# Two stacked LSTM layers with feed-forward parts on one core: half of layer 0's input products formed in the first two rounds and kept in SBUF, transposed inputs read from DRAM

## The chip, the cores and the metric

The kernel runs on one core of one Trainium2 chip. The metric is the device time of one execution in microseconds. Every view below is of one profiled execution of the kernel before the change, unless the text says otherwise. Line numbers (L463) are those of the kernel before.

## What is computed

There are 16 sequences of 128 tokens, and each token has 128 features. The reference, cut to what matters:

```python
def lstm(x, h0, Wx, Wh, b):                  # both layers, H = 128
    xW = einsum('ntd,dg->tng', x, Wx) + b    # input product, 4 gates of 128 columns
    def step(carry, xw_t):
        i, f, o, g = split(xw_t + prev_h @ Wh, 4)
        next_c = sigmoid(f) * prev_c + sigmoid(i) * tanh(g)
        next_h = sigmoid(o) * tanh(next_c)
    return all next_h, one after the other over the 128 tokens
x = x + L0_ffn(lstm(x, cond_1024, L0_cond_Wx, L0_cond_Wh, L0_cond_b))
x = x + L1_ffn(lstm(x, cond_1024, L1_cond_Wx, L1_cond_Wh, L1_cond_b))
```

`L0_ffn` picks one of 64 tiles per token by scores, evaluates a small spline with that tile's table and normalises. `L1_ffn` forms 64 sums, a 16-wide ReLU for each, and multiplies back to 128 features. The recurrence runs one token position at a time: this is a chain of 128 steps for each layer.

## The kernel before

**Tiling.** The 128 positions are cut into 16 chunks of 8 steps. One chunk holds 8 x 16 = 128 token rows. The kernel is written as 20 rounds (R0 to R19). Round n runs layer 0 on chunk n. Layer 1 starts at the second step of R2, and then follows layer 0 two chunks and one step behind. A round has 16 halves: an even half 2s belongs to step s of layer 0, an odd half 2s+1 to a step of layer 1. In R0 and R1 layer 0 runs alone, from the second step of R2 to R15 both layers run, and after R15 layer 1 is alone.

**One step.** TensorE adds the recurrent product to the PSUM bank `pre` (`h_part`, L487: 12 matmuls on the high half of h, then 8 on its low half). ScalarE takes tanh of the four gates (L688). VectorE mixes (L926) and forms the cell (L933), ScalarE takes the tanh of the cell (L692), and VectorE writes `h_high` (L939) and `h_now` (L944). GpSimd forms `h_low` (L392). Then the next step of that layer can start on TensorE.

**Input products.** Bank `pre[l][p]` holds the four gates of a whole chunk. ScalarE writes the bias into it (`set_bias`, L683, two gates each time), and TensorE adds x @ Wx, one gate per float32 matmul of 128 columns (`x_part`, L463). For layer 0 the x of the next chunk is transposed first (L584, `TURN_X_AT`), and ScalarE copies the result to SBUF (L724). The four products of layer 0 stand in halves 9 to 12 (`L0_X_AT`), those of layer 1 in halves 14, 15, 1 and 2.

**Order.** Nothing is scheduled by a program. Each engine's order is written out by hand, in tables of (half, place) pairs. An engine does its instructions strictly in that order, and waits by semaphores. So whatever stands behind a waiting instruction on its engine waits too. The feed-forward work of the chunks before fills the gaps (`fill` on each engine).

**Start.** SyncE issues 40 loads one after another (L315 to L352) before it comes to its loop. VectorE prepares the split weights and tables in pieces between the first steps (`set_up`). ScalarE scales layer 1's weights at halves 3, 5, 7 and 9 of R0 (`prepare_lstm1`), and GpSimd does two subtractions for them behind halves 7 and 11 (L402, L404). TensorE transposes the raw signatures behind the first step (L558), which waits for nine loads (`w_ffn0`).

Of the kernel before, what the change touches and what calls it, by code (L numbers as in the profile page):

```python
# [7 lines left out]
ALU = mybir.AluOpType  # L8
# [7 lines left out]
STEPS = 8  # L16
# [26 lines left out]
LAG1 = 1  # L43

# [12 lines left out]
L0_X_AT = [9, 10, 11, 12]  # L57
# [67 lines left out]
def build(nc, io, out):  # L125
    with ExitStack() as ctx:
# [18 lines left out]
        bias_rows = sb("bias_rows", [8, D])  # L145
# [5 lines left out]
        cond = sb("cond", [B, D])  # L151
        raw = sb("raw", [NT, D])
# [39 lines left out]
        x_t = [sb(f"x_t{p}", [D, TOK]) for p in range(2)]  # L192
# [64 lines left out]
        turned0 = sem("turned0")  # L257
# [5 lines left out]
        bias_ready, comp_b_ready = sem("bias_ready"), sem("comp_b_ready")  # L263
        bias_set, bank_open = [sem(f"bias_set{l}") for l in range(2)], sem("bank_open")
# [9 lines left out]
        xt_ps_ready, xt_ready, x_beta_ready = sem("xt_ps_ready"), sem("xt_ready"), sem("x_beta_ready")  # L274
# [39 lines left out]
        def _(sp):  # L314
            sp.dma_start(wh[0][:, :], io["L0_cond_Wh"]).then_inc(w_lstm0, 16)  # L315
            sp.dma_start(x_tok[0][:, :], x_dram[0]).then_inc(x_loaded[0], 16)
            sp.dma_start(cond[:, :], io["cond_1024"]).then_inc(w_cond, 16)
            sp.dma_start(x_tok[1][:, :], x_dram[1]).then_inc(x_loaded[1], 16)
# [3 lines left out]
            sp.dma_start(raw[:, :], io["L0_ffn_signatures_raw"]).then_inc(w_ffn0, 16)  # L322
# [48 lines left out]
        def _(pool):  # L371
# [66 lines left out]
        def _(pe):  # L438

            pe.wait_ge(ident_ready, 1)  # L440
            pe.wait_ge(w_bias0, 32)
            pe.transpose(ps_d[:, 0:8], bias_rows[:, :], ident[0:8, 0:8]).then_inc(turned0, 1)
# [9 lines left out]
            for l, p in BANKS:  # L452
                open_bank(l, p)
            pe.wait_ge(x_loaded[0], 16)
            pe.transpose(turn_ps, x_tok[0][:, :], ident[:, :]).then_inc(xt_ps_ready, 1)
            pe.wait_ge(w_cond, 16)
            pe.transpose(ps_c[:, 0:B], cond[:, :], ident[0:B, 0:B]).then_inc(turned0, 1)

            def x_part(l, p, src, q):
# [3 lines left out]
                pe.matmul(bank, wx[l][:, g * D:(g + 1) * D], src[:, :], start=False, stop=False, skip_group_check=True)  # L463
# [72 lines left out]

            def fill(r, half):
                p = r.parity
                c0, cx, c1, c2 = r - 1, r - 2, r - 3, r - 4
                prepare = r.k is not None or r.n < CHUNKS - 1  # L540
# [15 lines left out]
                if half == 1 and r.first:  # L556
                    pe.wait_ge(w_ffn0, 144)
                    pe.transpose(ps_d[:, 0:NT], raw[:, :], ident[0:NT, 0:NT]).then_inc(turned0, 1)  # L558
                for c, at, bank in ((c0, half, 1 - p), (cx, half + 2 * STEPS, p)):

                    if c.real and at in L1_X_AT:
# [6 lines left out]
                        x_part(1, bank, x1_t, q)  # L568
# [6 lines left out]
                if half == TURN_X_AT and prepare:  # L575

                    pe.wait_ge(x_loaded[1 - p], r.pairs(16, 16 + 16 * p))
                    if cx.real:
                        pe.wait_ge(x1t_ready, cx.count(1, 1))
                    elif r.first:  # L580
# [556 lines left out]
```

## Time and profile before

| | |
|---|---|
| median of 3 runs | 339.64 us (339.47 to 339.69) |
| the profiled execution | 339.49 us |
| its span in the trace | 337.7 us, so 1.8 us lie around it |
| TensorE matmul busy | 288.2 us (85%), 5739 matmuls |
| TensorE weight loads busy | 259.8 us |
| VectorE busy | 261.6 us (77%) |
| ScalarE busy | 207.3 us (61%) |
| GpSimd busy | 87.9 us (26%) |

All engines have their work interleaved step by step, and matmul busy time includes pipelining, so a share of 85% doesn't say by itself that TensorE sets the pace. What ends last has to be read stage by stage.

### The profile page before, as it was taken

The numbers are of one execution on the slowest core, as the hardware profiler recorded it, in microseconds if no ns is written. First come the engines' busy times: TensorE is split into PE (matmuls) and PEld (weight loads), VectorE is DVE, ScalarE is ACT, GpSimd is POOL, SyncE is SP. The second block draws the span as 40 slices with busy tenths as digits, with TensorE's granted clock in tenths as the row PEclk, the third lists the DMA queues.
The fourth block names the chain that finished last, engine by engine and source line by source line (L and its number), as shares of the span: only waits on it lengthen the run. The fifth ranks groups of instructions, "written<-read, shape, count | busy, mean of one in ns | idle before, by whom it ended". The sixth has DMA issues, their size and how long they took to land.

```text
span 337.7 us, 14758 instructions
## 1 busy us (share of the span) xinstructions
PE 288.2 (85%) x5739; PEld 259.8 (77%) x5739; DVE 261.6 (77%) x1677; ACT 207.3 (61%) x858; POOL 87.9 (26%) x352
## 2 busy tenths in 40 slices
PE   4454789999999999999999999999999998857441
PEld 4343678889898989898989898989989897745330
DVE  3478668788888889898988888888888888866353
ACT  3333345577767677677777676767677766654434
POOL 2031223232322323232323232323323322221110
DMA  3310000000000000000000000000000000000000
GB/s 89 92 18 12 2 11 2 10 5 10 3 20 2 18 5 18 2 15 8 2 21 2 19 3 17 6 17 3 19 3 20 12 3 10 2 12 2 8 2 17
DMA packets 8259, 4.58 MB, mean 14 GB/s; under 512 B 2977, under 2 KB 7676, under 8 KB 8188
## 3 DMA queue, kind: packets, MB, share of 16 engines
q1 hardware_dynamic: 8028, 3.36, 3.8%
q8 instruction: 45, 0.74, 0.9%
q10 hardware_dynamic: 160, 0.27, 0.3%
q14 instruction: 26, 0.21, 0.2%
HBM read 2.57 MB, written 1.05 MB: 11 GB/s over the span
## 4 chain that ended last, share of the span: by engine, by line
PE 68%; DVE 16%; ACT 8%; issue 3%; SPq 2%; DMA 1%; ACTq 0%; DVEq 0%
PE pre L487 37%; PE pre L463 20%; PE ps_d L572 4%; DVE mixed L926 4%; ACT gates L688 4%; ACT cell_tanh L692 3%; DVE h_high L939 3%; DVE gates L933 2%; DVE inner L1030 2%; PE ps_b L624 2%; PE ps_a L502 2%; PE ps_c L520 1%; PE ps_d L514 1%; DMA gamma<-in_L_ffn_norm_gamma 1%; ACT relus L700 1%
## 5 line engine op out<-in xcount | busy, mean ns | idle before, releaser
L487 PEld LDWEIGHTS pre<-h_high,whb 128*128 128x128 bf16 x3048 | 122.9, 108 | 50.2 <-DVE h_high L939 43.2
L487 PE MATMUL pre<-h_high,whb 128*128 128x16 f16 x3048 | 128.5, 177 | 27.2 <-DVE h_high L939 26.7
L392 POOL TENSOR_TENSOR h_low<-h_now,h_high 128x16 f16<-128x16 f32 x256 | 59.3, 232 | 235.7 <-DVE h_now L944 235.7
L463 PE MATMUL pre<-x_t,wx 128*128 128x128 f32 x256 | 96.4, 487 | 0.9 <-ACT wx L658 0.6
L487 PE MATMUL pre<-h_low,whb 128*128 128x16 f16 x2032 | 95.2, 176 | 0.0
L692 ACT ACTIVATE cell_tanh<-gates 128x16 f32<-128x16 f32 x256 | 55.3, 216 | 62.6 <-DVE gates L933 51.6
L688 ACT ACTIVATE gates<-pre 128x64 f32<-128x64 f32 x256 | 57.2, 223 | 51.0 <-PE pre L487 43.4
L487 PEld LDWEIGHTS pre<-h_low,whb 128*128 128x128 bf16 x2032 | 76.0, 105 | 0.5
L926 DVE SCALAR_TENSOR_TENSOR mixed<-gates 128x48 f32<-128x48 f32 x256 | 53.9, 210 | 26.7 <-ACT gates L688 23.4
L939 DVE TENSOR_TENSOR h_high<-mixed,cell_tanh 128x16 f16<-128x16 f32 x256 | 44.9, 175 | 29.2 <-ACT cell_tanh L692 20.1
L463 PEld LDWEIGHTS pre<-x_t,wx 128*128 128x128 f32 x256 | 63.8, 313 | 1.3 <-ACT wx L658 0.7
L700 ACT ACTIVATE relus<-s,kb,kw 128x128 f32<-128x128 f32 x128 | 61.1, 483 | 0.0
L933 DVE SCALAR_TENSOR_TENSOR gates<-mixed 128x16 f32<-128x16 f32 x256 | 46.7, 182 | 5.7
L944 DVE TENSOR_TENSOR h_now<-mixed,cell_tanh 128x16 f32<-128x16 f32 x256 | 43.2, 169 | 0.0
L1030 DVE SCALAR_TENSOR_TENSOR inner<-relus,kw,inner 128x128 f32<-128x128 f32 x112 | 38.9, 347 | 1.3
L683 ACT ACTIVATE pre<-bias_q 128x256 f32<-128x256 f32 x62 | 23.7, 382 | 0.0
L572 PE MATMUL ps_d<-wout,inner 128*128 128x128 f32 x32 | 12.7, 501 | 9.6 <-DVE inner L1030 8.5
L572 PEld LDWEIGHTS ps_d<-wout,inner 128*128 128x128 f32 x32 | 8.0, 311 | 11.3 <-DVE inner L1030 11.2
L416 POOL TENSOR_TENSOR rstd<-var_eps,minus_half 128x1 f32<-128x1 f32 x16 | 10.4, 649 | 1.3
L514 PE MATMUL ps_d<-h_high,win2b 128*128 128x128 f16 x48 | 7.8, 300 | 0.4 <-DVE o_tok L1079 0.4
L520 PE MATMUL ps_c<-tableb,one_hot_t 128*128 128x193 bf16 x32 | 7.8, 346 | 0.4 <-ACT one_hot_t L730 0.4
L624 PE MATMUL ps_b<-ident,x_tok 128*128 128x128 f32 x16 | 7.6, 475 | 0.4 <-DVE x_tok L1064 0.4
(158 smaller groups left out, 275.2 us busy)
## 6 DMA issues: line engine op xcount, KB each, us to landing
x_tok<-in_x SPq DMA_DIRECT2D x16, 64.0 KB
out_x<-o_tok SPq DMA_DIRECT2D x16, 64.0 KB
wh<-in_L_cond_Wh SPq DMA_DIRECT2D x2, 256.0 KB, 3.2
wx<-in_L_cond_Wx ACTq DMA_DIRECT2D x1, 256.0 KB, 3.7
wx<-in_L_cond_Wx SPq DMA_DIRECT2D x1, 256.0 KB, 4.0
beta<-in_L_ffn_norm_beta SPq DMA_DIRECT2D x1, 64.0 KB, 3.1
gamma<-in_L_ffn_norm_gamma SPq DMA_DIRECT2D x1, 64.0 KB, 3.6
table<-in_L_ffn_directions SPq DMA_DIRECT2D x2, 32.0 KB, 2.5
```

The lines of the kernel that those rows point to most:

```text
L392: nc.gpsimd.tensor_tensor(h_low[l][p][:, now], h_now[l][:, :], h_high[l][p][:, now], ALU.subtract).then_inc(part_ready[l][1], 1)
L463: pe.matmul(bank, wx[l][:, g * D:(g + 1) * D], src[:, :], start=False, stop=False, skip_group_check=True)
L487: mm = pe.matmul(pre[l][p][:, q, s], whb[l][:, wp, g * D:(g + 1) * D], h_part_of(l, was, part, before), start=False, stop=True, skip_group ...
L572: pe.matmul(ps_d[:, 0:D], inner[:, :], wout2[:, :], start=True, stop=False, skip_group_check=True)
L688: nc.scalar.activation(gates[l][:, IFO:IFO + 4], pre[l][c.parity][:, :, s], ACT.Tanh).then_inc(gates_ready[l], 1)
L692: nc.scalar.activation(cell_tanh[l][:, :], gates[l][:, CELL], ACT.Tanh, scale=0.5).then_inc(tanh_ready[l], 1)
L700: nc.scalar.activation(relus[:, j, :], s1[:, :], ACT.Relu, bias=kb1[:, j:j + 1], scale=kw1[:, j:j + 1]).then_inc(relus_ready, 1)
L926: nc.vector.scalar_tensor_tensor(out=mixed[l][:, :], in0=gates[l][:, IFO:IFO + 3], scalar=1.0, in1=gates[l][:, OPEN:CELL + 1:4], op0=ALU.a ...
L933: nc.vector.scalar_tensor_tensor(out=gates[l][:, CELL], in0=mixed[l][:, 2], scalar=0.5, in1=mixed[l][:, 1], op0=ALU.mult, op1=ALU.add).the ...
L939: nc.vector.tensor_tensor(h_high[l][c.parity][:, s * B:(s + 1) * B], mixed[l][:, 0], cell_tanh[l][:, :], ALU.mult).then_inc(part_ready[l][ ...
L944: nc.vector.tensor_tensor(h_now[l][:, :], mixed[l][:, 0], cell_tanh[l][:, :], ALU.mult).then_inc(h_ready[l], 1)
L1030: nc.vector.scalar_tensor_tensor(out=inner[:, :], in0=relus[:, j, :], scalar=kw2[:, j:j + 1], in1=inner[:, :], op0=ALU.mult, op1=ALU.add). ...
```

## The change

Layer 0's input products of gates 0 and 1 for chunks 2 to 15 are formed in R0 and R1. They are made for two chunks at a time: 14 units, each one matmul of 256 columns into the spare bank `pre[1][1]` (`early_part`). ScalarE copies each with its bias to `x_pre` in SBUF (`keep_early`). Later, ScalarE writes them from `x_pre` into the bank, in the place of the bias (`set_early`). TensorE adds only gates 2 and 3 in the rounds, in halves 10 and 12. x, the biases, the initial state and the signatures come from DRAM already transposed, laid out so ahead of the launch, so the transposes L442, L455, L457, L558 and L584 and the ScalarE copies L656 and L724 are gone. The transposed x is loaded whole, in six pieces (`x_t_loaded`). The work on layer 1's weights stands four halves later.

```diff
+EARLY_FROM, EARLY_GATES, GROUP = 2, 2, 2
+EARLY_UNITS = (CHUNKS - EARLY_FROM) // GROUP * EARLY_GATES
+EARLY_AT = [(0, s) for s in (0, 1, 2, 3, 6, 7)] + [(1, s) for s in range(STEPS)]
...
-L0_X_AT = [9, 10, 11, 12]
+FIRST_X_AT, L0_X_AT = [8, 9, 10, 11], [10, 12]
...
             sp.dma_start(wh[0][:, :], io["L0_cond_Wh"]).then_inc(w_lstm0, 16)
-            sp.dma_start(x_tok[0][:, :], x_dram[0]).then_inc(x_loaded[0], 16)
-            sp.dma_start(cond[:, :], io["cond_1024"]).then_inc(w_cond, 16)
-            sp.dma_start(x_tok[1][:, :], x_dram[1]).then_inc(x_loaded[1], 16)
+            sp.dma_start(x_t[:, 0], io["x_turned"][:, 0]).then_inc(x_t_loaded[0], 16)
+            sp.dma_start(cond[:, :], io["cond_turned"]).then_inc(w_cond, 16)
+            sp.dma_start(x_t[:, 1:4], io["x_turned"][:, 1:4]).then_inc(x_t_loaded[1], 16)
...
+            sp.dma_start(x_tok[0][:, :], x_dram[0]).then_inc(x_loaded[0], 16)
             sp.dma_start(wh[1][:, :], io["L1_cond_Wh"]).then_inc(w_lstm1, 16)
             sp.dma_start(wx[1][:, :], io["L1_cond_Wx"]).then_inc(w_lstm1, 16)
 
+            sp.dma_start(x_t[:, 4:7], io["x_turned"][:, 4:7]).then_inc(x_t_loaded[2], 16)
...
             sp.dma_start(kb2[0:M, :], column("L1_ffn_b2")).then_inc(w_ffn1, 16)
 
+            sp.dma_start(x_t[:, 7:10], io["x_turned"][:, 7:10]).then_inc(x_t_loaded[3], 16)
+            sp.dma_start(x_tok[1][:, :], x_dram[1]).then_inc(x_loaded[1], 16)
+            sp.dma_start(x_t[:, 10:13], io["x_turned"][:, 10:13]).then_inc(x_t_loaded[4], 16)
+            sp.dma_start(x_t[:, 13:], io["x_turned"][:, 13:]).then_inc(x_t_loaded[5], 16)
...
-                if r.first and (half, after) in ((7, 1), (11, 1)):
...
+                if r.first and (half, after) in ((11, 1), (15, 1)):
...
-            for l, p in BANKS:
+            for l, p in BANKS[:3]:
                 open_bank(l, p)
...
+            def early_part(unit):
+
+                m, q = unit // EARLY_GATES, unit % EARLY_GATES
+                g, at = GATE[q], slice(EARLY_FROM + GROUP * m, EARLY_FROM + GROUP * (m + 1))
+                if unit:
+                    pe.wait_ge(x_pre_ready, unit)
+                if q == 0:
+                    pe.wait_ge(x_t_loaded[1 + (at.stop - 2) // 3], 16)
+                pe.matmul(pre[1][1][:, 0:GROUP].rearrange("d q s b -> d (q s b)"), wx[0][:, g * D:(g + 1) * D],
+                          x_t[:, at].rearrange("d c t -> d (c t)"), start=True, stop=True,
+                          skip_group_check=True).then_inc(x_pre_ps_ready, 1)
...
+                if half % 2 == 0 and (r.n, half // 2) in EARLY_AT:
+                    early_part(EARLY_AT.index((r.n, half // 2)))
+                if (r.n, half) == (2, 0):
+                    pe.wait_ge(x_pre_ready, EARLY_UNITS)
+                    open_bank(1, 1)
...
-                if half == 1 and r.first:
-                    pe.wait_ge(w_ffn0, 144)
-                    pe.transpose(ps_d[:, 0:NT], raw[:, :], ident[0:NT, 0:NT]).then_inc(turned0, 1)
...
-                    pe.transpose(turn_ps, x_tok[1 - p][:, :], ident[:, :]).then_inc(xt_ps_ready, 1)
...
             def prepare_lstm1(half):
-                if half == 3:
+                if half == 7:
...
+            def keep_early(unit):
+
+                m, q = unit // EARLY_GATES, unit % EARLY_GATES
+                act.wait_ge(x_pre_ps_ready, unit + 1)
+                nc.scalar.activation(x_pre[:, GROUP * m:GROUP * (m + 1), q],
+                                     pre[1][1][:, 0:GROUP].rearrange("d q s b -> d (q s b)"), ACT.Identity,
+                                     bias=bias_q[:, 0, q:q + 1]).then_inc(x_pre_ready, 1)
```

SyncE, the end of the loads of the start. Before, the loop with `x_tok` follows the last load of the weights (`kb`):

```order
L348 DMA kb<-in_L_ffn_b 64x8
L349 DMA kw<-in_L_ffn_W 64x8
L350 DMA wout<-in_L_ffn_Wout 64x128
L352 DMA kb<-in_L_ffn_b 64x1 [waits kb2_clear]
L360 DMA x_tok<-in_x 128x1x128 [waits xt_ps_ready,x_beta_ready] x5
```

And in the changed kernel at the same place:

```order
L353 DMA kb<-in_L_ffn_b 64x8
L354 DMA kw<-in_L_ffn_W 64x8
L355 DMA wout<-in_L_ffn_Wout 64x128
L357 DMA kb<-in_L_ffn_b 64x1 [waits kb2_clear]
L359 DMA x_t<-in_x_turned 128x384
L360 DMA x_tok<-in_x 128x1x128
L361 DMA x_t<-in_x_turned 128x384
L362 DMA x_t<-in_x_turned 128x384
L369 DMA x_tok<-in_x 128x1x128 [waits x_beta_ready] x5
```

The piece of x with chunks 7 to 9 (the first `x_t` row here, `x_t_loaded3`) stands behind all loads of the feed-forward weights.

TensorE, R0, from the products behind step 5 of layer 0 to step 7. Before:

```order
L463 MATMUL pre_1<-x_t,wx 128x128 x2
L487 MATMUL pre_0<-h_high_0,whb 128x16 [waits part0_ready0]
L487 MATMUL pre_0<-h_high_0,whb 128x16 x11
L487 MATMUL pre_0<-h_low_0,whb 128x16 [waits part1_ready0]
L487 MATMUL pre_0<-h_low_0,whb 128x16 x7
L463 MATMUL pre_1<-x_t,wx 128x128
L487 MATMUL pre_0<-h_high_0,whb 128x16 [waits part0_ready0]
```

In the changed kernel:

```order
L465 MATMUL pre_1<-x_t,wx 128x128 x2
L489 MATMUL pre_0<-h_high_0,whb 128x16 [waits part0_ready0]
L489 MATMUL pre_0<-h_high_0,whb 128x16 x11
L489 MATMUL pre_0<-h_low_0,whb 128x16 [waits part1_ready0]
L489 MATMUL pre_0<-h_low_0,whb 128x16 x7
L547 MATMUL pre_1<-x_t,wx 128x256 [waits x_t_loaded3,x_pre_ready]
L489 MATMUL pre_0<-h_high_0,whb 128x16 [waits part0_ready0]
```

Behind step 6 (the four h rows) stands unit 4 of the early products, with a wait for chunks 7 to 9 of x, ahead of step 7.

TensorE, R1, around step 4 of layer 0. Before:

```order
L487 MATMUL pre_1<-h_low_1,whb 128x16 [waits part1_ready0]
L487 MATMUL pre_1<-h_low_1,whb 128x16 x7
L520 MATMUL ps_c<-tableb,one_hot_t 128x193 [waits one_hot_t_ready,table_ready]
L520 MATMUL ps_c<-tableb,one_hot_t 128x193
L463 MATMUL pre_0<-x_t,wx 128x128 [waits bias_set0,xt_ready]
```

In the changed kernel:

```order
L489 MATMUL pre_1<-h_low_1,whb 128x16 [waits part1_ready0]
L489 MATMUL pre_1<-h_low_1,whb 128x16 x7
L547 MATMUL pre_1<-x_t,wx 128x256 [waits x_t_loaded5,x_pre_ready]
L522 MATMUL ps_c<-tableb,one_hot_t 128x193 [waits one_hot_t_ready,table_ready]
L522 MATMUL ps_c<-tableb,one_hot_t 128x193
L489 MATMUL pre_1<-h_high_1,whb 128x16 [waits part0_ready0]
```

An early product of 256 columns stands ahead of the gather of the table rows (L520 before, L522 now), and the product behind the gather has gone to a later half.

## Rows read from the trace of the kernel before

**Rows 1.** The chain that ended last, shares of the span by engine.

```profile
PE 68%; DVE 16%; ACT 8%; issue 3%; SPq 2%; DMA 1%; ACTq 0%; DVEq 0%
```

**Rows 2.** Stretches in R14, R15: length, busy PE, PEld, DVE, ACT, POOL, clock, DMA.

```profile
256.00:273.00 17.00, 16.73 (x344) 15.45 (x342) 14.56 (x99) 12.18 (x53) 4.69 (x19) 1.00 0.07 16
274.00:291.00 17.00, 15.32 (x331) 13.65 (x329) 14.53 (x100) 11.41 (x49) 5.14 (x20) 1.00 0.03 7
```

**Rows 3.** Timeline of ScalarE, gates of halves 9 and 14, R14 then R15.

```profile
266.07 0.22 ACT L688 ACTIVATE gates<-pre 128x64 f32<-128x64 f32 x1
...
271.59 0.22 ACT L688 ACTIVATE gates<-pre 128x64 f32<-128x64 f32 x1
...
283.76 0.22 ACT L688 ACTIVATE gates<-pre 128x64 f32<-128x64 f32 x1
...
289.15 0.22 ACT L688 ACTIVATE gates<-pre 128x64 f32<-128x64 f32 x1
```

**Rows 4.** Timeline of TensorE in R15, halves 4 and 11; idle before and releaser in brackets.

```profile
278.31 0.80 PE L572 MATMUL ps_d<-wout,inner 128*128 128x128 f32 x2 [0.25 <-DVE inner L1030]
...
285.12 0.49 PE L487 MATMUL pre<-h_high,whb 128*128 128x16 f16 x12 [0.24 <-DVE h_high L939]
```

**Rows 5.** Timeline of SyncE's queue in the start: start us, us to issue, load.

```profile
1.17 0.80 SPq L316 DMA_DIRECT2D x_tok<-in_x  x1
...
2.46 0.65 SPq L318 DMA_DIRECT2D x_tok<-in_x  x1
...
8.47 0.44 SPq L332 DMA_DIRECT2D wh<-in_L_cond_Wh  x1
...
23.94 0.60 SPq L352 DMA_DIRECT2D kb<-in_L_ffn_b  x1
```

**Rows 6.** DMA issues: size and median us from issue to landing.

```profile
wh<-in_L_cond_Wh SPq DMA_DIRECT2D x2, 256.0 KB, 3.2
...
table<-in_L_ffn_directions SPq DMA_DIRECT2D x2, 32.0 KB, 2.5
```

**Rows 7.** Timeline of TensorE, R0, step 7 of layer 0.

```profile
25.04 0.49 PE L487 MATMUL pre<-h_high,whb 128*128 128x16 f16 x12 [1.34 <-DVE h_high L939]
```

**Rows 8.** Timeline of TensorE, R10, halves 8 to 10.

```profile
194.26 0.49 PE L520 MATMUL ps_c<-tableb,one_hot_t 128*128 128x193 bf16 x2
194.53 0.52 PE L487 MATMUL pre<-h_high,whb 128*128 128x16 f16 x12
...
195.14 0.78 PE L463 MATMUL pre<-x_t,wx 128*128 128x128 f32 x2
195.70 0.51 PE L487 MATMUL pre<-h_high,whb 128*128 128x16 f16 x12
```

**Rows 9.** GpSimd's L404 and VectorE's L878, that overlap it: ns min/median/max, first, last.

```profile
22.60 1.15 POOL L404 TENSOR_TENSOR whb<-wh,whb 128x512 bf16<-128x512 f32 x1
...
L878 DVE TENSOR_TENSOR csum<-csum,sig_t x6: 165/173/1082, 22.3 to 25.0; 128x8 f32<-128x8 f32 x6
```

**Rows 10.** Timeline, end of R0: x_beta on GpSimd, score weights on VectorE.

```profile
27.39 0.48 POOL L424 TENSOR_TENSOR x_beta<-x_tok,beta 128x128 f32<-128x128 f32 x1
...
27.98 0.27 DVE L832 TENSOR_TENSOR score_wb<-score_r,score_wb 128x104 bf16<-128x104 f32 x1
```

**Rows 11.** ScalarE's costs by line: busy us, mean ns.

```profile
L683 ACT ACTIVATE pre<-bias_q 128x256 f32<-128x256 f32 x62 | 23.7, 382 | 0.0
...
L677 ACT ACTIVATE whb<-wh 128x512 bf16<-128x512 f32 x1 | 0.6, 613 | 0.0
```

**Rows 12.** Timeline, R1, step 4: the gather, then ScalarE behind it.

```profile
36.62 0.48 PE L520 MATMUL ps_c<-tableb,one_hot_t 128*128 128x193 bf16 x2
...
37.14 0.23 ACT L735 ACTIVATE spline<-ps_c 128x65 f32<-128x65 f32 x1
```

**Rows 13.** Timeline of TensorE, starts of layer 0's steps: R1 step 5, R2 step 1.

```profile
37.99 0.48 PE L487 MATMUL pre<-h_high,whb 128*128 128x16 f16 x12 [0.41 <-DVE h_high L939]
...
45.98 0.49 PE L487 MATMUL pre<-h_high,whb 128*128 128x16 f16 x12 [0.20 <-DVE h_high L939]
```

More of the change, by code:

```diff
@@ L144, in build @@
         biasb = sb("biasb", [128, CH + D], BF16)
[L145 removed]
+        bias_cols = sb("bias_cols", [D, 2, 4])
         bias_q = sb("bias_q", [D, 2, 4])
@@ L191, in build @@
         x_tok = [sb(f"x_tok{p}", [TOK, D]) for p in range(2)]
-        x_t = [sb(f"x_t{p}", [D, TOK]) for p in range(2)]
+        x_t = sb("x_t", [D, CHUNKS, TOK])
+        x_pre = sb("x_pre", [D, CHUNKS - EARLY_FROM, EARLY_GATES, TOK])
         x_beta = [sb(f"x_beta{p}", [TOK, D]) for p in range(2)]
@@ L462, in x_part @@
                 bank = pre[l][p][:, q].rearrange("d s b -> d (s b)")
-                pe.matmul(bank, wx[l][:, g * D:(g + 1) * D], src[:, :], start=False, stop=False, skip_group_check=True)
+                pe.matmul(bank, wx[l][:, g * D:(g + 1) * D], src, start=False, stop=False, skip_group_check=True)
             def h_part(l, c, s, between):
@@ L574, in fill @@
                               skip_group_check=True).then_inc(ffn1_ps_ready, 1)
[L575 to L580, printed above, removed]
-                        pe.wait_ge(xt_ready, 1)
-                    else:
-                        pe.wait_ge(xt_ready, 2)
-                    pe.transpose(turn_ps, x_tok[1 - p][:, :], ident[:, :]).then_inc(xt_ps_ready, 1)
                 if half == FFN1_IN_AT[0] and c1.real:
@@ L708, in fill @@
                     prepare_lstm1(half)
-                if here in BIAS0_AT and (r.k is not None or r.n < CHUNKS - 1):
-                    set_bias(0, 1 - p, BIAS0_AT.index(here))
+                if half % 2 == 1 and not late and (r.n, half // 2) in EARLY_AT:
+                    keep_early(EARLY_AT.index((r.n, half // 2)))
+                if here in BIAS0_AT and r.n < CHUNKS - 1:
+                    if here == BIAS0_AT[0] and r.n + 1 >= EARLY_FROM:
+                        set_early(r - -1)
+                    else:
+                        set_bias(0, 1 - p, BIAS0_AT.index(here))
                 if here in BIAS1_AT and c0.real:
@@ L721, in fill @@
                     nc.scalar.activation(gelu[:, 0:CH], ps_a[:, SCORES:SCORES + CH], ACT.Gelu).then_inc(gelu_ready, 1)
-                if here == X_T_AT and (r.k is not None or r.n < CHUNKS - 1):
-                    act.wait_ge(xt_ps_ready, r.count(1, 2))
-                    nc.scalar.activation(x_t[1 - p][:, :], turn_ps, ACT.Identity).then_inc(xt_ready, 1)
                 if here == H_TOK_AT and c0.real:
@@ L1128 @@
     arrays, io = {}, {}
+    x = _np.asarray(inputs["x"])
+    laid = dict(inputs)
+    laid["x_turned"] = x.reshape(B, CHUNKS, STEPS, D).transpose(3, 1, 2, 0).reshape(D, CHUNKS, TOK)
+    laid["cond_turned"] = _np.asarray(inputs["cond_1024"]).T
+    laid["bias_turned"] = _np.stack([_np.asarray(inputs[f"L{l}_cond_b"]).reshape(4, D)[GATE].T for l in range(2)], axis=1)
+    laid["signatures_turned"] = _np.asarray(inputs["L0_ffn_signatures_raw"]).T
     for name in _INS:
-        a = _np.ascontiguousarray(inputs[name])
+        a = _np.ascontiguousarray(laid[name])
         arrays[f"in_{name}"] = a
```

82 lines of the change are left out of this document (35 added, 47 removed).

## The prediction

> **What bounds the kernel now.** I read the chain of waits first: TensorE holds 68% of it [rows 1]. That invites a simple sum. The change takes two products out of each round of layer 0, at 0.56 us each (a product starts at 195.14, and the next recurrent part at 195.70) [rows 8]. Over the 13 rounds with both layers and layer 0 products (R2 to R14) that is 14.6 us.
>
> The second view is the busy table by stretch, to test this sum. In R14 TensorE is busy for 16.73 of 17 us. R15 has neither layer 0 products nor their transpose, since no chunk follows, and TensorE is busy for 15.32 [rows 2]. So the kernel holds its own experiment. The reader is to see how little time came of it. In R14 the gates of half 9 start at 266.07 and those of half 14 at 271.59: 5.52 us, with four products between. In R15 the same way takes 289.15 - 283.76 = 5.39 us, with none [rows 3]. Four products gone, and 0.13 us won. The timeline says why: in R15 TensorE stands idle 0.24 us ahead of half 11 and waits for VectorE's h_high [rows 4]. VectorE has the spline and norm work of the chunk before in these halves, and takes as long as TensorE. Both are bounds here at once.
>
> In R0 and R1 it is different. Layer 0 runs alone, a step takes about 2 us and is a latency loop: TensorE, ScalarE, VectorE, ScalarE, VectorE, TensorE. TensorE waits 1.34 us for h_high ahead of step 7 of R0 [rows 7]. Into these gaps the change puts its early products.
>
> **The change part by part.** Everything is counted as lateness against the trace of before.
>
> *The loads.* The early products need x long before its turn. Unit 4 (behind step 6 of R0) is the first that needs chunks 7 to 9. Their load is the 43rd that SyncE issues, behind the last of the weights, because it issues in written order. The last of those starts at 23.94 and takes 0.60 [rows 5], so the place behind it is 24.58 with the usual gap. What moves it: two x_tok loads of 0.80 and 0.65 become plain ones of some 0.44 (-0.57) [rows 5]. One x_tok load (about 0.7) and the load of chunks 4 to 6 (0.44) come in ahead, with two gaps of 0.05 (+1.24). So it is issued at about 25.25. Landing takes 2.5 us for 32 KB and 3.2 for 256 KB [rows 6]; for 192 KB I take 3.0. The data are there at 28.25 (27.5 to 29.2).
>
> *The stall.* TensorE reaches unit 4 at 22 to 23 us and stands there until 28.25. Behind it in TensorE's order is the recurrent part of step 7, and behind that every other engine's work. The price of a 256-column product isn't in the trace. It lies between one of 128 columns (0.56) and two of them (1.12). A 193-column matmul costs 0.135 (two from 194.26 to 194.53) and a 16-column one 0.03 (20 from 194.53 to 195.14) [rows 8], so most of the price goes with the columns, and I take 0.90. Step 7 starts at 29.15, where it started at 25.04 [rows 7]: +4.1. On ScalarE the copy to x_pre (256 columns, like 0.38 for the bias) and the moved weight pass of 0.61 [rows 11] stand ahead of the gates of step 7. They end about 0.2 after these gates could have started (0 to 0.5). Sum +4.3.
>
> *What the stall swallows.* The start loses the wait of L558 and four transposes, which brings the first steps forward by 1 to 2 us. Unit 2 waits for chunks 4 to 6, and GpSimd's L402 blocks VectorE once in step 5. All of this lies ahead of 28.25, so it is costed at nothing. The stall covers it; if that cover were gone, it would be worth about 1.4 us in the kernel's favour.
>
> *GpSimd beside VectorE.* L404 moves from behind half 11 to behind half 15 of R0. It takes 1.15 us, and one of the small sums of VectorE that met it took 1.08 instead of 0.17 [rows 9]. In the new place it follows x_beta (27.39 + 0.48 = 27.87 by the old clock), and L832 starts at 27.98, ahead of the mix of the next step [rows 10]. If L832 is held until 29.02, the mix is 0.8 late. If it isn't, 0. I take 0.8, since the nearest row shows the block (0 to 1.1). The Trainium skill (SBUF — State Buffer, "Who interferes with whom") says that a VectorE instruction with two SBUF inputs and a GpSimd one that reads SBUF shut each other out for the whole instruction; L832 has two such inputs, so by the rule the sum has 0.8 here, and without it 0.
>
> *R1.* Every step now has an early product of 0.90 in a step of 2.0. In steps 0 to 3 the gap holds it: 0.61 of recurrent part, 0.90, and at most 0.5 of other matmuls. If they held not, it would be 0.1 to 0.3 each. In step 4 it stands ahead of the gather. The gather started at 36.62, ScalarE's copy of the spline row at 37.14 right behind it [rows 12], and on ScalarE the tanh of the cell comes after that copy. The gather is 0.90 later, the slack about 0.15: +0.75 (0.4 to 1.0). Steps 5 to 7 of R1 and step 0 of R2 took 45.98 - 37.99 = 7.99 together [rows 13]. Now TensorE's own work fills them: step 5 has 0.61 + 0.90 + 0.56 = 2.07, step 6 another 0.3 for the transpose of x1 (2.37), step 7 has 0.61 + 0.90 + 2 x 0.56 = 2.63, and step 0 of R2 has 0.61 + 0.56, some 0.45 for the scores and 0.4 for the bank that is opened late (2.0). That is 9.05: +1.1 (0.2 to 2.0). The 0.3, 0.45 and 0.4 are estimates from the matmuls of [rows 8].
>
> *The rounds with both layers.* R15 gives 0.13 for four products out. Two stay here, in halves 10 and 12; between them is a half without, so VectorE sets the pace nearly as in R15. I take 0.11 a round (0.05 to 0.13), over 13 rounds -1.4. The transpose in half 3 is costed at nothing: in R15 it is absent, and L572 behind half 4 waits 0.25 us for VectorE's last inner sum [rows 4]. Without that cover it would be 0.2 a round, -2.6. The ScalarE copy of x (one a round) lies in ScalarE's idle time. `set_early` costs what `set_bias` cost (0.38). The tail of layer 1 has nothing of this.
>
> **Sum.** +4.3 + 0.8 + 0.75 + 1.1 - 1.4 = +5.5. On the profiled execution's 339.49 us this gives 345.0 (span 343.2); the median of the runs is 0.15 above that execution, which is below what I can tell.
>
> **The rivals.**
>
> *TensorE is the bound after all* (the other side). If each round gave back its two products, 13 x 1.12 = 14.6 instead of 1.4, the kernel would come to 345.0 + 1.4 - 14.6 = 331.8. For it speaks the chain's 68% and the 98% busy of R14. Against it speaks R15, where twice the relief gave 0.13. It decides from 0.53 us a round on (6.95 / 13). I give it 5%.
>
> *The load comes in time.* If unit 4 didn't wait, step 7 would be about 1.4 early instead of 4.3 late: 345.0 - 5.7 = 339.3, no change. It needs the load about 6 us sooner than the queue of [rows 5] has it. I give 5% to this and to anything else that ends within 0.2% of before, and 2% to cases that end a little below.
>
> *The clock falls in the stall.* The trace shows the granted clock at 1.00 (the 2.4 GHz level) in all stretches that I read, as in [rows 2], but it holds no idle time of TensorE of 5 us between matmuls. If the steps behind the stall ran at 1.2 GHz, the 0.61 and 0.90 of a step would double. One or two steps would then be some 0.6 longer each, and the time 345.6 to 346.2. I give this 13%. The Trainium skill (TensorE: Matmul & The Clock Gate, "Why this matters for your kernels") warns that an idle stretch between bursts of matmuls puts the array back to half clock; by that rule this rival would be the likelier one.
>
> **How the numbers follow.** The forecast as summed has 75%, the clock rival 13%, both slower; 5% and 5% as above, 2% below. What a measurement tells from no change is about 0.2% (0.7 us). Faster: 5 + 2 = 7%. Same: 5%. Slower: 88%. The bounds of the terms, not all at once on one side: load -0.75 to +0.95, product and copy -0.3 to +0.5, L404 -0.8 to +0.3, step 4 -0.35 to +0.25, the four steps -0.9 to +0.9, the rounds -0.3 to +0.8 and -2.6 if the transpose counts. I take 342.2 to 347.4.
>
> **What the changed profile would show.** A long idle time of TensorE in R0 ahead of the 256-column product of unit 4, released by the load of x, ending near 28 us; the load issued near 25.2. The 256-column product at about 0.9. A VectorE instruction of about 1 us beside L404 at the end of R0. The spline copy late in step 4 of R1, and step 7 of R1 at 2.6. Rounds R3 to R14 at about 17.6 where they were 17.7. What would make it wrong: SyncE issuing faster than before, a round that is shorter by half a microsecond or more, or one that is longer because ScalarE's reads of x_pre don't hide.

## The result and the profile after

The changed kernel takes 344.95 us (median of 4 runs, 344.65 to 345.32) against 339.66 us of the kernel before (4 runs on the same chip, 339.47 to 339.72): a ratio of 1.0157, 95% interval 1.0141 to 1.0174. It is 5.3 us slower. The forecast was 345.0. The profiled execution took 344.65 us, its span is 342.7 us.

The chain of waits of the changed kernel. It answers to [rows 1]:

```profile
PE 48%; DVE 26%; ACT 13%; SPq 7%; issue 5%; DMA 1%; POOL 0%; ACTq 0%; DVEq 0%
```

SyncE's queue had 2% of the chain and has 7% now. The place is in R0, ahead of the load of chunks 7 to 9. First the timeline of SyncE's queue (answers to [rows 5]):

```profile
9.32 0.43 SPq L339 DMA_DIRECT2D x_t<-in_x_turned  x1
...
24.27 0.59 SPq L357 DMA_DIRECT2D kb<-in_L_ffn_b  x1
24.91 0.59 SPq L359 DMA_DIRECT2D x_t<-in_x_turned  x1
```

L359 is the load of chunks 7 to 9. It is issued at 24.91 us, behind the last of the weights. Then TensorE and what follows it (answers to [rows 7] and [rows 10]), from the timeline of the end of R0:

```profile
28.17 1.19 PE L547 MATMUL pre<-x_t,wx 128*128 128x256 f32 x2 [6.92 <-DMA x_t<-in_x_turned]
29.15 0.51 PE L489 MATMUL pre<-h_high,whb 128*128 128x16 f16 x12
29.39 0.47 ACT L691 ACTIVATE x_pre<-pre,bias_q 128x256 f32<-128x256 f32 x1 [6.46 <-PE pre L547]
...
29.77 0.62 ACT L678 ACTIVATE whb<-wh 128x512 bf16<-128x512 f32 x1
...
30.53 0.21 DVE L935 SCALAR_TENSOR_TENSOR mixed<-gates 128x48 f32<-128x48 f32 x1 [6.11 <-ACT gates L704]
...
31.75 0.48 POOL L433 TENSOR_TENSOR x_beta<-x_tok,beta 128x128 f32<-128x128 f32 x1
...
32.20 1.15 POOL L413 TENSOR_TENSOR whb<-wh,whb 128x512 bf16<-128x512 f32 x1
...
32.34 1.13 DVE L844 TENSOR_TENSOR score_wb<-score_r,score_wb 128x104 bf16<-128x104 f32 x1
33.39 0.20 DVE L935 SCALAR_TENSOR_TENSOR mixed<-gates 128x48 f32<-128x48 f32 x1
```

The reader is to see four things. TensorE stands 6.92 us ahead of unit 4, and the releaser is the load of x. Step 7 starts at 29.15, where it started at 25.04. ScalarE has the copy to x_pre and a weight pass ahead of the gates of step 7. And L844 (L832 of before) takes 1.13 us instead of 0.27 while GpSimd's L413 (L404 of before) runs beside it, as L878 did in [rows 9], and the mix of step 0 of R1 comes only at 33.39.

Step 4 of R1 (answers to [rows 12]):

```profile
41.83 1.20 PE L547 MATMUL pre<-x_t,wx 128*128 128x256 f32 x2
...
42.82 0.53 PE L522 MATMUL ps_c<-tableb,one_hot_t 128*128 128x193 bf16 x2
43.39 0.23 ACT L753 ACTIVATE spline<-ps_c 128x65 f32<-128x65 f32 x1 [1.06 <-PE ps_c L522]
43.51 0.21 ACT L708 ACTIVATE cell_tanh<-gates 128x16 f32<-128x16 f32 x1
```

The gather stands behind the early product and ScalarE waits 1.06 us for it. And the two stretches of R14 and R15 (columns as in [rows 2]):

```profile
260.70:277.70 17.00, 15.96 (x342) 14.48 (x340) 14.55 (x99) 11.99 (x52) 4.78 (x19) 0.50 0.06 15
278.70:295.70 17.00, 15.33 (x331) 13.66 (x329) 14.53 (x100) 11.41 (x49) 5.19 (x20) 0.50 0.02 6
```

TensorE is busy 0.77 us less in R14, and the round is only 0.09 us shorter. VectorE does what it did.

The lateness against the trace of before, at the starts of TensorE's steps and of the gates:

| place | before | after | late |
|---|---|---|---|
| mix of R0 step 7 | 26.19 | 30.53 | +4.34 |
| mix of R1 step 0 | 28.17 | 33.39 | +5.22 |
| R1 step 4, TensorE | 36.00 | 41.21 | +5.21 |
| R1 step 5, TensorE | 37.99 | 43.99 | +6.00 |
| R2 step 1, TensorE | 45.98 | 52.04 | +6.06 |
| R5, gates of half 1 | 98.03 | 103.57 | +5.54 |
| R15, gates of half 1 | 274.92 | 279.61 | +4.69 |

### The profile page after: what moved, and what is told of

Its sections match the earlier page's. It is cut to its first block, busy times and chain, and to the rows that moved or that the text cites. A ratio compares the mean times of both kernels' runs of the same rounds, so it can differ in the third digit from the quotient of the medians.

```text
span 342.7 us, 14654 instructions
## 1 busy us (share of the span) xinstructions
PE 286.4 (84%) x5692; PEld 250.1 (73%) x5692; DVE 260.1 (76%) x1675; ACT 209.0 (61%) x856; POOL 89.2 (26%) x352
## 4 chain that ended last, share of the span: by engine, by line
PE 48%; DVE 26%; ACT 13%; SPq 7%; issue 5%; DMA 1%; POOL 0%; ACTq 0%; DVEq 0%
PE pre L489 25%; PE pre L465 13%; ACT cell_tanh L708 7%; DVE mixed L935 6%; DVE h_high L948 5%; DVE gates L942 5%; ACT gates L704 4%; PE ps_d L588 4%; DVE inner L1039 2%; PE ps_b L629 2%; PE ps_a L504 2%; DVE h_now L953 2%; DVE one_hot L1024 2%; PE pre L547 1%; ACT s L759 1%
## 5 line engine op out<-in xcount | busy, mean ns | idle before, releaser
L489 PEld LDWEIGHTS pre<-h_high,whb 128*128 128x128 bf16 x3048 | 118.1, 108 | 56.2 <-DVE h_high L948 49.3
L401 POOL TENSOR_TENSOR h_low<-h_now,h_high 128x16 f16<-128x16 f32 x256 | 60.6, 237 | 239.1 <-DVE h_now L953 239.1
L935 DVE SCALAR_TENSOR_TENSOR mixed<-gates 128x48 f32<-128x48 f32 x256 | 53.0, 207 | 32.1 <-ACT gates L704 28.9
L465 PE MATMUL pre<-x_t,wx 128*128 128x128 f32 x200 | 73.4, 478 | 1.7 <-ACT wx L659 1.3
L465 PEld LDWEIGHTS pre<-x_t,wx 128*128 128x128 f32 x200 | 49.2, 308 | 2.7 <-ACT wx L659 1.6
L547 PE MATMUL pre<-x_t,wx 128*128 128x256 f32 x28 | 16.3, 685 | 8.4 <-DMA x_t<-in_x_turned 8.3
L684 ACT ACTIVATE pre<-bias_q 128x256 f32<-128x256 f32 x48 | 18.3, 381 | 0.0
L547 PEld LDWEIGHTS pre<-x_t,wx 128*128 128x128 f32 x28 | 6.8, 302 | 8.7 <-issue 8.5
L691 ACT ACTIVATE x_pre<-pre,bias_q 128x256 f32<-128x256 f32 x14 | 6.6, 469 | 9.0 <-PE pre L547 8.5
```

Of the source, the lines that this page charges most:

```text
L401: nc.gpsimd.tensor_tensor(h_low[l][p][:, now], h_now[l][:, :], h_high[l][p][:, now], ALU.subtract).then_inc(part_ready[l][1], 1)
L465: pe.matmul(bank, wx[l][:, g * D:(g + 1) * D], src, start=False, stop=False, skip_group_check=True)
L489: mm = pe.matmul(pre[l][p][:, q, s], whb[l][:, wp, g * D:(g + 1) * D], h_part_of(l, was, part, before), start=False, stop=True, skip_group ...
L935: nc.vector.scalar_tensor_tensor(out=mixed[l][:, :], in0=gates[l][:, IFO:IFO + 3], scalar=1.0, in1=gates[l][:, OPEN:CELL + 1:4], op0=ALU.a ...
```

## The experiments

Each kernel was timed against the kernel before on the same chip (339.55 to 339.78 us there); intervals are of the ratio to it. "A steady round" is the distance of the same gates in neighbouring rounds, R5 to R13.

**Loads first.**

```diff
 sp.dma_start(x_t[:, 4:7], ...)
+sp.dma_start(x_t[:, 7:10], ...)
+sp.dma_start(x_t[:, 10:13], ...)
+sp.dma_start(x_t[:, 13:], ...)
 for half in range(2):                 # table loads, weights
...
-sp.dma_start(x_t[:, 7:10], ...)      # and the other two
```

> The changed kernel, with the loads of chunks 7 to 15 of the transposed x issued right behind that of chunks 4 to 6, ahead of the spline table and the weights of layer 1's second part. The theory (the stall ahead of unit 4 of R0 is a late load and nothing else): TensorE waited 6.9 us for that load, so step 7 of R0 starts near 22.2 us where it started at 29.15, and the kernel takes 338.0 to 339.3 us, 5.7 to 6.9 less than the changed kernel. The rival (what is late is only moved on, since the table and the weights now land about 1.5 us later and the setup on VectorE waits for them in R1): 341 to 345 us.

339.34 us, ratio 0.9986 (0.9977 to 0.9995), at the upper edge of what I expected (338.0 to 339.3). Three lines in another order are worth 5.6 us, and the changed kernel becomes as good as the one before. TensorE's waits by releaser in this run (us in total, times, longest):

```profile
PE pre L547 <- DMA x_t<-in_x_turned: 1.5, 1, 1.5
```

The wait of 6.9 is gone; that of unit 2 for chunks 4 to 6 stays. TensorE starts step 7 of R0 at 23.21 (22.2 expected), and its gates start at 24.01, 1.83 us ahead of before. But at step 1 of R2 the kernel is 0.45 us late again: L844 still takes 1.13 us beside GpSimd's subtraction, step 4 of R1 is as late as in the changed kernel, and steps 5 to 7 are longer. So it loses 2.3 us from step 7 of R0 to here, gains 0.6 from here to the end, and is as good as before only by its shorter start.

**GpSimd's and ScalarE's weight work back in its old places.**

```diff
-if r.first and (half, after) in ((11, 1), (15, 1)):
+if r.first and (half, after) in ((7, 1), (11, 1)):
...
-if half == 7:                         # prepare_lstm1: 7, 9, 11, 13
+if half == 3:                         # 3, 5, 7, 9
```

> The changed kernel, with the four ScalarE passes over layer 1's weights back behind halves 3, 5, 7 and 9 of R0, and GpSimd's two subtractions of whole weight matrices back behind halves 7 and 11, as before the change. The theory (GpSimd's second subtraction blocks the h_now of the last step of R0 for 0.86 us, and nothing hides it behind the stall; ahead of the stall it is swallowed): 0.9 to 1.2 us less than the changed kernel, 343.8 to 344.1 us. The rival (the block of 0.86 us is made up later or stands in both places): 344.9 us.

344.37 us, 1.0135 (1.0121 to 1.0149): 0.58 less than the changed kernel, where 0.9 to 1.2 was expected, and the two profiled executions are only 0.14 apart (344.51 and 344.65). By the trace the theory's size is there at first: the gates of R1 step 1 start 1.06 us earlier (0.27 by ScalarE, the rest by the block). Half of it is lost again by step 1 of R2, as the steps up to there run at the lower clock level longer in this execution (below).

**Transposed inputs alone.**

```diff
-EARLY_AT = [(0, s) for s in (0, 1, 2, 3, 6, 7)] + [(1, s) for s in range(STEPS)]
+EARLY_AT = []
-FIRST_X_AT, L0_X_AT = [8, 9, 10, 11], [10, 12]
+FIRST_X_AT, L0_X_AT = [9, 10, 11, 12], [9, 10, 11, 12]
```

(`set_bias` for every chunk, and the weight work in its old places.)

> The changed kernel without the early products: x, biases and initial state are read transposed, but all four products of each chunk are formed in the round before it, in halves 9 to 12, the bias goes into the bank as before the change, and the layer 1 weight work on ScalarE and GpSimd is back in its old places. The theory (the shorter start, which the stall swallowed, is worth its 2.8 us when nothing covers it, and the transpose of x in half 3 of each round was hidden): 336.9 us, 336.0 to 338.2. First rival (the transposes of x weren't hidden and are worth 0.2 us a round more): 334.3 us. Second rival (the start's gain is lost to a load that is late next): 339 us or more.

338.85 us, 0.9975 (0.9966 to 0.9984). My expectation was wrong by 2 us, and the second rival had the cause (its 339 or more is just missed). The gates are 2.87 us ahead at step 1 of R0 and only 1.02 at step 2. ScalarE's timeline says why:

```profile
13.12 0.52 ACT L662 ACTIVATE whb<-wh 128x384 bf16<-128x384 f32 x1 [2.08 <-DMA wx<-in_L_cond_Wx]
13.54 0.29 ACT L663 ACTIVATE whb<-wh 128x128 bf16<-128x128 f32 x1
13.74 0.20 ACT L701 ACTIVATE gates<-pre 128x64 f32<-128x64 f32 x1
```

A weight pass for layer 1 waits for its load, and the gates of step 2 stand behind it. The gates of half 1 in R5 and in R13, eight rounds apart, give the steady round:

```profile
97.15 0.22 ACT L701 ACTIVATE gates<-pre 128x64 f32<-128x64 f32 x1
...
238.73 0.22 ACT L701 ACTIVATE gates<-pre 128x64 f32<-128x64 f32 x1
```

It is 17.70 us, as before (17.69), though the transpose of x in half 3 is gone: it was hidden.

**Two products left out.** The kernel above with `L0_X_AT = [10, 12]` and `range(2, 4)`.

> As the kernel with transposed inputs alone, but the products of the first two gates (i and f) of chunks 2 to 15 are left out altogether, so the output isn't the reference's. It shows what two products a round are worth with nothing paid for them. The theory (TensorE and VectorE bind together, so two products are worth 0.08 to 0.11 us in a round with both layers): 1.1 to 1.5 us less than the kernel with transposed inputs alone. The rival (TensorE is the bound, 1.12 us a round): 14.6 us less.

337.79 us, 0.9945 (0.9932 to 0.9957): 1.06 less than transposed inputs alone. Steady round 17.63.

**No product left.** The same with none of the four.

> The kernel with transposed inputs alone (338.85 us), with all four products of layer 0 left out for chunks 2 to 15, so the output isn't the reference's. Two left out gave 1.06 us, 0.08 a round. The theory (R15 of the kernel before, which has none, was 0.13 us shorter; VectorE sets the pace then): 0.1 to 0.2 us a round, 336.0 to 337.3 us. The rival (TensorE binds and each product counts its 0.56 us): about 307 us.

337.18 us, 0.9921 (0.9908 to 0.9933): 1.67 less than transposed inputs alone. The same two gates as above:

```profile
96.59 0.23 ACT L702 ACTIVATE gates<-pre 128x64 f32<-128x64 f32 x1
...
237.00 0.22 ACT L702 ACTIVATE gates<-pre 128x64 f32<-128x64 f32 x1
```

The steady round is 17.55. So 2.24 us of TensorE's products in a round (4 x 0.56) are worth 0.15 us. That each of them counts its 0.56 us is out. The first two give 0.07 of this and the other two 0.08, so no pair is worth more than the other.

**The gather first.** In step 4 of R1, on the kernel with the loads first.

```diff
     gathering.then_inc(gathered, 1)
+if (r.n, half) == (1, GATHER_AT):
+    early_part(EARLY_AT.index((1, GATHER_AT // 2)))
```

> The kernel with the loads first (339.34 us), and in step 4 of R1 the gather of the spline table ahead of the early product instead of behind it. The theory (of step 4's lateness the early product ahead of the gather is the cause; it was +0.79 us in the changed kernel): 0.7 to 0.8 us less, 338.5 to 338.7 us. The rival (the early product then holds up the recurrent part of step 5 by as much, so it only changes places): 339.3 us.

338.14 us, 0.9958 (0.9945 to 0.9971): 1.2 less than with the loads first. Gates of step 5: 37.77 against 38.58, so 0.81 is the step itself, as expected (0.7 to 0.8). The two profiled executions are 1.6 us apart, and the other 0.8 goes with the clock, which rose sooner in this one (1.00 in the record from about 39 us to 46; the four steps to step 1 of R2 took 7.87 us against 8.64). I take the clock to be behind the 0.4 that is over in the medians too, but only one execution of each kernel was profiled.

**GpSimd's subtraction in four.**

```diff
-nc.gpsimd.tensor_tensor(whb[1][:, 2], wh[1][:, :], whb[1][:, 1], ALU.subtract)
+nc.gpsimd.tensor_tensor(whb[1][:, 2, piece], wh[1][:, piece], whb[1][:, 1, piece], ALU.subtract)
```

(one piece of 128 x 128 behind each of halves 15 of R0, 1, 3 and 5 of R1)

> The kernel with the loads first, and GpSimd's last subtraction over layer 1's weights (128 x 512, 1.15 us) cut into four of 128 x 128, behind halves 15 of R0 and 1, 3 and 5 of R1. The theory (VectorE is shut out for the whole of a GpSimd instruction, and four short ones of about 0.3 us fit into a step's gaps): 0.6 to 0.9 us less, 338.4 to 338.7 us. The rival (each piece blocks a VectorE instruction of the loop by its own length, so four pieces cost what one costs, or more): 339.3 us or above.

338.76 us, 0.9976 (0.9967 to 0.9984): 0.58 less than with the loads first. The intervals of the two overlap, so the times alone don't show the gain. A piece and the instruction that was shut out, from its timeline:

```profile
25.71 0.42 POOL L416 TENSOR_TENSOR whb<-wh,whb 128x128 bf16<-128x128 f32 x1
25.85 0.40 DVE L849 TENSOR_TENSOR score_wb<-score_r,score_wb 128x104 bf16<-128x104 f32 x1
```

The piece takes 0.42 and VectorE's instruction 0.40, where it took 1.13 beside the whole. In both cases VectorE's instruction ends 0.12 us behind GpSimd's: it is shut out until that ends. The gates of step 1 of R1 start at 27.89 against 28.91. The pieces behind them aren't free: the gates of steps 2 and 3 each lose some of this again (0.1 and 0.3), and 0.62 is left at step 4 (35.19 against 35.81). That is the gain of the cut. That this profiled execution is 1.2 us shorter (338.20 against 339.43) is the clock again, which rose at 41 us instead of 46. The executions of this one kernel lie between 338.20 and 339.60.

**Early products only where hidden.** Ten instead of fourteen, chunks 12 to 15 with all four products in the ordinary place, loads of chunks 4 to 6 ahead of the small ones, the subtraction in four.

```diff
-EARLY_AT = [... (0, 1, 2, 3, 6, 7)] + [(1, s) for s in range(STEPS)]
+EARLY_AT = [... (0, 1, 2, 3, 6, 7)] + [(1, s) for s in range(4)]
+REST_AT = [(0, 15), (1, 1), (1, 3), (1, 5)]
```

> Early products only where a step has room for them: ten, for chunks 2 to 11, behind steps 0 to 3, 6 and 7 of R0 and 0 to 3 of R1; chunks 12 to 15 get all four products in the round before. The fourth bank is opened in half 9 of R1. All loads of x ahead of the table, that of chunks 4 to 6 ahead of the small ones; GpSimd's last subtraction in four pieces. The theory, by terms against the kernel with the loads first: subtraction -0.7, no early product at the gather -0.75, steps 5 to 7 of R1 and 0 of R2 -0.65, no wait for chunks 4 to 6 up to -1.3, two more rounds' products +0.3: 336.0 to 337.0 us, faster than both kernels. The rival (each of these is taken back by the load of layer 1's weights, which ScalarE waits for in step 3 of R0): 337.5 to 338.5 us.

336.99 us, 0.9929 (0.9917 to 0.9940), at the upper end of what the theory had. The record of this run holds no change of the clock at all, so this gain is without it. Rounds with early products take 17.63 us in this run and those without 17.70.

**All mended.** All fourteen early products, with the loads first (chunks 4 to 6 earlier still), the gather first and the subtraction in four.

> All fourteen early products kept, with each of the places mended that the runs found: the loads of x ahead of the table (chunks 4 to 6 ahead of the small loads), the gather ahead of the early product in step 4 of R1, and GpSimd's last subtraction in four pieces. By terms against the kernel with the loads first (339.34 us): gather first -1.2, subtraction in four -0.6, chunks 4 to 6 earlier -1.1. The theory (the terms add up, as they lie one behind the other in the loop of layer 0): 336.2 to 336.8 us. The rival (they don't add: a later wait, the weights of layer 1 or VectorE's setup in R0 and R1, takes back the start): 337.5 us or more.

336.09 us, 0.9902 (0.9885 to 0.9919). It is 0.1 under my range; the terms add up, with the clock's part in that of the gather. It is 3.5 us faster than the kernel before and 8.9 faster than the changed one, with the same arithmetic in it.

**The clock.** Three kernels with matmuls of zeros that are added to the sums, so that values stay as they are: 512 columns in every half from R2 on (on the kernel with the loads first); 512 up to R4 and 256 from R5 on; 512 up to R4 and 384 in the eight halves without products of x (both on the ten-product kernel). Layer 1's halves follow one round later in each. The second and third have no zeros where layer 1 runs alone.

```diff
     if part == 1:
         between()
+        pe.matmul(pre[l][p][:, :]...[:, 0:cols], whb[l][:, 0, 0:D], zeros[:, 0:cols], start=False, ...)
```

> The kernel with the loads first, and one matmul with 512 columns of zeros added to the sums of every half from R2 on, between the two parts of the recurrent product: work that changes no value and only keeps TensorE busy. The question is the clock. The theory (TensorE's matmuls ran at the 1.2 GHz level nearly throughout, 421 ns for one 128-column pass of an fp32 product; they took 273 ns for 7 us after the densest steps of R1, where the record has 1.00; denser work keeps that level): the granted clock stays at 1.00 in the rounds, the pass takes 275 ns, and the time is within some 10 us of 339. The rival (the level is not kept, or VectorE's loop leaves too much idle time): the clock is at 0.50 and each half is 0.4 us longer, 400 us or more.

> The kernel with early products only where hidden (336.99 us), and matmuls of zeros added in every half: 512 columns in R2 to R4, 256 from R5 on. With 512 columns throughout, a steady round took 17.53 us at a granted clock of 1.00, against 17.63 at 0.50 without them, and the rounds before the clock rose were up to 3 us longer. The theory (at the higher level TensorE is no longer what a half waits for but the zeros are, so fewer columns give more): the clock stays at 1.00, a steady round takes 17.1 to 17.4 us, and the kernel 335 to 338 us. The rival (with fewer columns the higher level is lost): rounds of 18.5 us at 0.50, 350 us or more. Second rival (VectorE's work sets a round of 17.5 us whatever TensorE does): 17.5 us at 1.00, 339 us.

> As the run with 256 columns, but from R5 on with 384 columns, and only in the eight halves of a round that have no products of x. The theory: the clock stays at 1.00, as the products fill the other halves; a steady round of 17.1 to 17.4 us, 335 to 338 us in all. The rival (higher level lost): rounds of 18.3 us at 0.50, 348 us or more.

350.52 (1.0320, 1.0295 to 1.0345, two executions), 365.81 (1.0772, 1.0719 to 1.0826) and 359.66 us (1.0588, 1.0543 to 1.0632). In the first the level came up, as expected, but the time was 11 us above 339, not within 10; in the other two my expectations were wrong by over 20 us. First the run with 512 columns throughout; its stretches have length, busy time of the five engines, clock and DMA:

```profile
60.00:75.00 15.00, 14.14 (x270) 11.91 (x271) 9.64 (x67) 7.64 (x35) 3.37 (x14) 0.50 0.02 7
75.00:80.00 5.00, 4.44 (x101) 3.85 (x100) 4.15 (x28) 3.53 (x14) 1.62 (x6) 0.84 0.02 5
80.00:100.00 20.00, 18.31 (x412) 15.62 (x414) 17.33 (x115) 14.02 (x59) 5.66 (x22) 1.00 0.02 7
...
200.00:217.50 17.50, 16.12 (x364) 13.80 (x369) 15.20 (x102) 12.42 (x52) 5.17 (x20) 1.00 0.04 11
```

The clock went up between 75 and 80 us and stayed for the rounds with both layers. A steady round there took 17.53 us, with zeros in each half that hold up the next matmul for 0.21 us. At 0.50 the zeros cost more (0.38 us each): R2 took 20.19 us (17.18 without them) and R3 18.31 (17.24). The profiled execution is 10.0 us longer than that without zeros: 4.6 up to R5, -1.0 in the ten rounds from R5 to R14, 0.6 in R15, and 5.9 in the end, where layer 1 runs alone at 0.50 again (2.36 us a step with zeros in it, 2.02 without). With fewer columns the level was lost near 110 us (first rivals right, though they had shorter rounds), and the rounds took 19.6 to 20.2 and 19.0 to 19.2 us. The clock row of the page of the 256-column run, 40 slices of 9.1 us:

```profile
PEclk9997555599995555555555555555555555555555
```

So a TensorE at twice the clock, with the zeros to carry, makes the round no shorter than leaving all products out does (17.53 and 17.55). That both end at the same floor, and that it isn't TensorE's, isn't shown: TensorE is still busy for 16.1 of 17.5 us in the one (over 3 us of it zeros) and for 15.7 in the other, and no kernel here ran at 1.00 without zeros for whole rounds. Nor is the floor shown to be VectorE's (busy 15.2 of 17.5 us), since no run took work off VectorE. And work put onto TensorE does count: at 0.50 the zeros held it 2.7 us a round in the second kernel and 2.2 in the third, and the rounds were 2.0 to 2.5 and 1.4 us longer, while 2.2 us of products taken out gave 0.15. The zeros stand between the two parts of the recurrent product, ahead of the gates, and the products behind both; whether that makes the difference wasn't tested.

## Why the prediction was right, and where it wasn't

**What bounds the kernel.** Right in what products are worth: R15 as the kernel's own experiment gave 0.13 us for four, and the run without them gave 0.15 a round. That VectorE sets the pace once they are gone stays an argument; no run shows it.

**The loads.** Issued at 24.91 (forecast 25.25), landing took 3.1 us (3.0), and TensorE goes on at 28.17 (28.25). The product held it 0.98 us, not 0.90, and step 7 starts at 29.15, to the digit as forecast. In part this is luck: the issue was 0.34 sooner, and landing, the way from landing to matmul (0.14, not put) and the product took as much more together.

**The stall.** +4.34 against +4.3. That the late load is its cause is shown: with three loads moved, the wait of 6.9 us and 5.6 us of the time go. The rival "the load comes in time" (339.3) was this very case, and its price came out: 339.34.

**What the stall swallows.** Put at 1.4 us if uncovered. In the kernel with the loads first it is 1.83 at step 7 of R0; with transposed inputs alone 1.10, as ScalarE's weight pass then waits for its load. So how much the stall covered depends on where that pass stands.

**GpSimd beside VectorE.** +0.86 against +0.8. L844 was held until L413 had ended. The Trainium skill (SBUF — State Buffer, "Who interferes with whom") has this as an exclusive lock; the trace agrees, with 1.13 us beside an instruction of 1.15 and 0.40 beside one of 0.42.

**R1.** Steps 0 to 3 held their early products in the gap, as forecast (+5.22 at the mix of step 0, +5.21 at step 4). Step 4: +0.79 against +0.75, and 0.81 back when the gather goes first.

**Steps 5 to 7 of R1 and step 0 of R2.** This is the term of the sum that was mis-sized: +1.1 was put and +0.06 was measured, outside its own range (0.2 to 2.0). (Its working adds up to 9.09 us for the four steps, where it says 9.05.) It has two causes. At the lower clock the term is +0.66, seen in the kernel with the loads first, from its gates of step 5 to those of step 1 of R2:

```profile
38.58 0.22 ACT L704 ACTIVATE gates<-pre 128x64 f32<-128x64 f32 x1 [0.69 <-PE pre L489]
...
47.22 0.22 ACT L704 ACTIVATE gates<-pre 128x64 f32<-128x64 f32 x1 [0.69 <-PE pre L489]
```

That is 8.64 us against 7.98 of before; the four steps took 2.00, 2.21, 2.43 and 2.00, where the estimate had 2.07, 2.37, 2.63 and 2.0. The other 0.6 goes with the clock: in the changed kernel's profiled execution TensorE's matmuls were shorter from 48.2 to about 55 us, and the four steps took 8.04; step 7 took 1.96 and not the 2.6 of the forecast. In four more kernels with all the early products and no zeros the same way took 8.65, 8.00, 7.92 and 7.87 us, and it is short where the record has 1.00 on it. From the timeline of TensorE, step 6 and step 7 of R1 and what follows:

```profile
46.59 1.20 PE L547 MATMUL pre<-x_t,wx 128*128 128x256 f32 x2
47.59 0.63 PE L465 MATMUL pre<-x_t,wx 128*128 128x128 f32 x2
...
48.71 0.68 PE L547 MATMUL pre<-x_t,wx 128*128 128x256 f32 x2
...
52.64 0.47 PE L465 MATMUL pre<-x_t,wx 128*128 128x128 f32 x2
```

The early product takes 0.68 instead of 1.20.

**The rounds with both layers.** -1.37 from step 1 of R2 to R15, against -1.4, but not made as I had it. A steady round gave 0.085 us, not 0.11 (17.69 to 17.60), and 0.06 in the other kernels with early products (17.63). The argument that two products less give nearly what four give was wrong: the steady rounds with four, two and none are 17.70, 17.63 and 17.55. R2 gave about 0.5 alone, most of it where layer 1's first step and layer 0's stand close (0.96 us between two gates where it was 1.36), still at the higher clock; in the ten-product kernel, at the lower level, these gates are 1.36 apart. R4 was 0.1 longer than before (17.80), which I didn't look into. So the term is right in its sum by luck and too high for the early products themselves: ten steady rounds gave 0.85.

**The clock.** Here the prediction misread its rows. It took the 1.00 in [rows 2] for the 2.4 GHz level. Durations say otherwise. A 128-column fp32 product is recorded as two matmuls; these are the ns min/median/max of one, over the whole run, before and then after:

```profile
L463 PE MATMUL pre<-x_t,wx x256: 421/421/582, 6.8 to 309.6; 128*128 128x128 f32 x128
```

```profile
L465 PE MATMUL pre<-x_t,wx x200: 273/421/580, 5.2 to 314.3; 128*128 128x128 f32 x100
```

And two stretches of the changed kernel (length, busy time and count of TensorE, clock, DMA):

```profile
52.00:54.00 2.00, 1.71 (x47) 1.00 0.14 41
...
56.00:58.00 2.00, 1.74 (x41) 0.50 0.00 0
```

At a recorded 0.50 (1.2 GHz) such a matmul takes 421 ns, and 273 only in the short stretch of 1.00. The kernel before, recorded as 1.00 from end to end, has none under 421 in 256. Its TensorE was at 1.2 GHz all along. The changed kernel's early product of 1.20 us at 46.59 stands at a recorded 1.00 too. So the record shows 1.00 up to the first change of level that it holds, whatever the level is. So the rival "the clock falls in the stall" had nothing to fall from: the 0.51 and 1.20 us behind the stall are those ahead of it. The rule that I cited for it, of the Trainium skill (TensorE: Matmul & The Clock Gate, "Why this matters for your kernels"), isn't contradicted; its section "What's actually happening" in the same page says that the throttled state is the default and that activity releases it, and with that the traces agree. In the changed kernel the level rose at 48.2 us, behind steps 5 and 6 of R1, in which TensorE hardly stands idle (busy for 2.00 of 2.00 us from 46 to 48). In the kernel with the loads first it rose in R0 too:

```profile
9.62 0.68 PE L547 MATMUL pre<-x_t,wx 128*128 128x256 f32 x2
```

In the changed kernel the same product took 1.20 us at 9.71, with the same TensorE work ahead of it. So where the level rises differs from execution to execution. What it gave was a gain that no case of mine had, and one that can't be put on the edit alone.

The terms of the forecast add up to 5.55, and the profiled execution is 5.16 us longer than before (344.65 - 339.49). The terms differ by +0.04, +0.06, +0.04, -1.04 and +0.03, and +0.4 behind the last o_tok and +0.1 around the span were not put. The result is near because the stall was sized well. That it is within 0.05 us of the median is luck: the microsecond missed in the four steps was made up by small misses the other way, by what wasn't put, and by the median, which lies 0.3 above the profiled execution.

## What to carry to other kernels

Work that is moved earlier needs its inputs earlier: before anything else, look up at which place of the issuing queue its load stands, because one load behind the weights cost more here (5.6 us) than the moved work gave (1.4 us in the rounds). A product taken off an engine that is 98% busy is worth what the loop beside it leaves, and a stretch of the same kernel without that work tells how much that is. Read an engine's clock from the duration of one repeated instruction, not from the recorded level alone, and before a gain of half a microsecond is put on an edit, see whether the clock rose at the same place in both executions.

## What the runs showed of the hardware

TensorE runs this kernel at 1.2 GHz nearly throughout although it is busy for 98% of a round; a 128-column matmul of an fp32 product takes 421 ns there and 273 at the granted clock of 1.00, and in the runs at 1.00 a 512-column bf16 matmul of zeros holds up what follows for 0.21 us. The twelve 16-column recurrent matmuls hardly gain by it (0.49 and 0.46 us). Matmuls of zeros can bring the level up and hold it for 200 us, but cost more on the way (350.52 us) than the level gives. GpSimd's subtraction shut out the VectorE instruction that met it until it ended (1.13 us beside one of 1.15), and cut into pieces the first did so for 0.40. The third piece made VectorE's copy L927, which has one input, take 0.49 us instead of 0.21, beside 0.42 of GpSimd's.
